# Up projection of the experts: 192 input features contracted as 128 and 64, the 64 on both row halves

**Profile.** One profiled execution on the slowest core, in us unless ns is written; L12 is line 12 of the kernel. 1 busy time (PEld: TensorE's weight loads), 2 busy tenths in 40 slices (PEclk: granted clock), 3 DMA queues, 4 the chain that ended last, 5 costly groups with the idle time before them and its releaser, 6 DMA issues. The chain is left out here.

```text
span 1445.4 us, 53777 instructions
## 1 busy us (share of the span) xinstructions
PE 1292.4 (89%) x22275; PEld 1248.9 (86%) x22275; DVE 891.7 (62%) x1573; ACT 481.5 (33%) x1143; POOL 348.4 (24%) x390
## 2 busy tenths in 40 slices
PE   7899999999999999999999992069999899749993
PEld 6899999999999999999999992069999788629993
DVE  1588898998988889989899881000111485621114
ACT  1234343333333433433334331023433222303331
POOL 0012112122121121121211210277777000041111
PEclk9999999999999999999999996569999887559997
DMA  8677777899966999867999746795555000066992
GB/s 280 240 268 271 262 277 276 280 300 296 316 245 243 292 287 319 292 238 251 295 297 301 291 174 121 163 221 159 159 159 158 12 1 1 1 189 201 274 275 97
DMA packets 196486, 317.25 MB, mean 219 GB/s; under 512 B 140040, under 2 KB 154364, under 8 KB 171868
## 3 DMA queue, kind: packets, MB, share of 16 engines
q1 hardware_dynamic: 184732, 282.75, 61.5%
q0 software_dynamic: 11712, 33.94, 8.3%
HBM read 277.28 MB, written 39.36 MB: 219 GB/s over the span
## 5 line engine op out<-in xcount | busy, mean ns | idle before, releaser
L313 PE MATMUL rows<-ktab,fold_y 128*64 128x98 f32 x12288 | 556.0, 247 | 0.0
L313 PEld LDWEIGHTS rows<-ktab,fold_y 128*64 128x64 f32 x12288 | 534.5, 136 | 0.2 <-issue 0.2
L496 POOL TENSOR_TENSOR power<-token_rows 98x196 f32<-98x196 f32 x192 | 163.7, 853 | 715.5 <-ACT token_rows L449 715.5
L351 PE MATMUL cols<-ktab,fold_x 128*64 128x98 f32 (+1 forms) x6144 | 297.8, 248 | 0.9 <-issue 0.9
L351 PEld LDWEIGHTS cols<-ktab,fold_x 128*64 128x64 f32 (+1 forms) x6144 | 272.1, 124 | 13.5 <-issue 13.5
L385 DVE TENSOR_TENSOR fold_x<-rows,high 128x392 f32<-128x392 f32 x384 | 199.3, 561 | 80.8 <-PE rows L313 74.8
L370 DVE TENSOR_TENSOR fold_y<-image 128x1024 f32<-128x1024 f32 x192 | 233.3, 1215 | 23.9 <-DMA image<-in_x 23.9
L374 DVE TENSOR_TENSOR fold_y<-image 128x1024 f32<-128x1024 f32 x192 | 233.0, 1213 | 0.0
L441 ACT COPY second<-cols 98x196 f32<-98x196 f32 x192 | 61.9, 322 | 405.5 <-PE cols L351 405.5
L655 PE MATMUL bank<-weight,by_sign 128*128 128x192 f32 x864 | 163.3, 348 | 22.9 <-ACT by_sign L853 22.9
L655 PEld LDWEIGHTS bank<-weight,by_sign 128*128 128x128 f32 x864 | 158.2, 265 | 23.6 <-issue 17.7
(11 more groups left out here) (149 smaller groups left out, 799.0 us busy)
## 6 DMA issues: line engine op xcount, KB each, us to landing
image<-in_x SPq DMA_DIRECT2D x192, 1024.0 KB, 5.9
power<-mags SPq DMA_DIRECT2D x28, 514.5 KB
power<-mags SPq DMA_DIRECT2D x56, 257.2 KB
w_fc<-in_w_fc SPq DMA_DIRECT2D x24, 576.0 KB, 4.5
w_proj<-in_w_proj SPq DMA_DIRECT2D x24, 576.0 KB, 5.6
weight<-in_tok_w SPq DMA_DIRECT2D x12, 432.0 KB, 5.4
low<-left_cols SPq DMA_DIRECT2D x192, 4.6 KB
low<-left_rows SPq DMA_DIRECT2D x192, 4.6 KB
```

The source lines that it names most:

```text
L313: mm = nc.tensor.matmul(parity(rows_ps[i][h][m:m + MH, j * U:(j + 1) * U], g), fold_y[:, i, 2 * g + a, q * P + m:q * P + m + MH], ktab[:, ...
L351: mm = nc.tensor.matmul(parity(cols_ps[slot][m:high, t * U:(t + 1) * U], g), fold_x[:, i, 2 * g + a, t * V + m:t * V + high], ktab[:, 2 * ...
L496: ins = nc.gpsimd.tensor_tensor(power2[:, i].rearrange("p (w v) -> p w v", w=2), squares[:, i, :, 0:V], squares[:, i, ::-1, V:U], ALU.add)
```

**Timings so far.**

- time, median of 3: 1446.49 us (1445.57 to 1451.83)
- profiled execution: its time, its span: 1447.22 us, 1445.4 us
- mean granted TensorE clock: 0.924 of full speed
- TensorE busy over the span: 1292.4 us (89%)
- up, all 24 tiles (L1284): 70.8 us, 576 records
- down, all 24 tiles (L1295): 50.6 us, 288 records
- turn, all 24 tiles (L1271): 15.0 us, 96 records
- gelu, all 24 tiles (L1334): 42.3 us, 144 instructions
- w_fc load of a tile: 576 KB, 4.5 us from issue to landing
- w_proj load of a tile: 576 KB, 5.6 us from issue to landing

**Reference program.**

```python
for e in range(N_EXPERTS):                       # 8 experts, H = 192, F = 768
    w = jnp.sum(jnp.where(topk_i == e, topk_w, 0.0), axis=-1)
    he = jax.nn.gelu(x @ Wfc[e] + bfc[e], approximate=True) @ Wproj[e] + bproj[e]
    out = out + w[:, None] * he
```

**Patch.** The weights of `up` are laid out as 128 rows: six blocks of 128x128 for the first 128 features, and three blocks in which rows 0 to 63 hold the last 64 features for chunk m and rows 64 to 127 the same features for chunk m + 3. `turn` writes the last 64 features twice, into partitions 0 to 63 and 64 to 127. `up` goes through three pairs of chunks. The signal to ScalarE is given once for all six chunks, not after three.

```diff
@@ new function, host side
+def expert_rows(w_fc):
+    w = w_fc.reshape(EXPERTS, E, 2, FC // 2, P)
+    first = w[:, 0:P].reshape(EXPERTS, P, FC, P)
+    second = w[:, P:].transpose(0, 2, 1, 3, 4).reshape(EXPERTS, P, FC // 2, P)
+    return np.ascontiguousarray(np.concatenate([first, second], 2))
@@ buffers (REST = E - P = 64)
-        w_fc = sb("w_fc", [EH, XT, 2, FF])
+        w_fc = sb("w_fc", [P, XT, FC + FC // 2, P])
-        features = sb("features", [EH, 2, 2, P])
+        features = sb("features", [P, 2, 2, P])
@@ turn
+                nc.tensor.matmul(bank[q][:, 0:P], slot_rows[:, i, 0:P], ident[:], start=True, stop=True)
                 for h in range(2):
-                    mm = nc.tensor.matmul(bank[q][0:EH, h * P:(h + 1) * P], slot_rows[:, i, h * EH:(h + 1) * EH],
+                    mm = nc.tensor.matmul(bank[q][h * REST:(h + 1) * REST, P:2 * P], slot_rows[:, i, P:E],
                                           ident[:], start=True, stop=True)
@@ up
-                for f in range(FC):
-                    o = bank[2 + 2 * q + f // 3][:, f % 3 * P:(f % 3 + 1) * P]
+                for m in range(FC // 2):
+                    o = [bank[2 + 2 * q + h][:, m * P:(m + 1) * P] for h in range(2)]
                     for h in range(2):
-                        mm = nc.tensor.matmul(o, w_fc[:, i, h, f * P:(f + 1) * P], features[:, q, h],
-                                              start=h == 0, stop=h == 1)
-                    if f % 3 == 2:
-                        mm.then_inc(fc_mm, 1)
+                        nc.tensor.matmul(o[h], w_fc[:, i, h * (FC // 2) + m], features[:, q, 0],
+                                         start=True, stop=False)
+                    for h in range(2):
+                        part = slice(h * REST, (h + 1) * REST)
+                        mm = nc.tensor.matmul(o[h], w_fc[part, i, FC + m], features[part, q, 1],
+                                              start=False, stop=True)
+                mm.then_inc(fc_mm, 1)
@@ gelu (ScalarE)
-                    if f % 3 == 0:
-                        act.wait_ge(fc_mm, 2 * j + f // 3 + 1)
+                    if f == 0:
+                        act.wait_ge(fc_mm, j + 1)
@@ copy_features (VectorE)
-                    dve.wait_ge(fc_mm, 2 * (j - 1))
-                V_.tensor_copy(features[:, q].rearrange("p h n -> p (h n)"), bank[q][0:EH, 0:2 * P])\
+                    dve.wait_ge(fc_mm, j - 1)
+                V_.tensor_copy(features[:, q].rearrange("p h n -> p (h n)"), bank[q][:, 0:2 * P])\
                     .then_inc(feat_copied, 1)
```

More of the change, by code:

```diff
@@ L1077 @@
 WIDE = E + 2
+REST = E - P
 def routing_tables():
@@ L1181, in load @@
                 one = bass.ds(e, 1)
-                sp.dma_start(w_fc[:, i], d["w_fc"][one].rearrange("a p h f -> (a p) h f")).then_inc(w_in[i], 16)
+                sp.dma_start(w_fc[:, i], d["w_fc"][one].rearrange("a p c f -> (a p) c f")).then_inc(w_in[i], 16)
                 sp.dma_start(b_fc[:, i], d["b_fc"][one].rearrange("a p f -> (a p) f")).then_inc(w_in[i], 16)
@@ L1550, in layout @@
         "b_proj": np.asarray(w["L0_ffn_bproj"]),
-        "w_fc": np.ascontiguousarray(np.asarray(w["L0_ffn_Wfc"]).reshape(EXPERTS, 2, EH, FF).transpose(0, 2, 1, 3)),
+        "w_fc": expert_rows(np.asarray(w["L0_ffn_Wfc"])),
         "w_proj": np.ascontiguousarray(
```

**After the run.** Slower: a run takes 1.6% more time than it did.

The changed kernel takes 1468.86 us (median of 4 runs, 1467.95 to 1471.44) beside 1446.03 us of the kernel before on the same chip: 1.0165 times as long, 95% interval 1.0135 to 1.0194. It is slower by some 23 us, where 10 us less had been forecast.

The account below looks back on a forecast made before the run. TensorE was taken to pace the stage of the experts, with transfers the floor after the change; 7.2 us from about 18 steady passes and 3.4 from six end passes, summed as 10 us, gave 1436.5 us, range 1430 to 1443.

Parts of the forecast that it names:

- TensorE sets the pace of the stage, 5.07 us a tile without idle time: Stage of the experts: up 2.68, turn 0.43 and down 1.96 us follow without idle time, 5.07 us per tile of 128 slots.
- The pairs on opposite row halves overlap: In up, paired 64-row matmuls overlap, at an estimated 0.26 us a pair, from image-stage matmuls running three at a time.
- Up becomes 6 x 0.223 + 3 x 0.26 = 2.12 us: Up: six full matmuls at 0.223 us plus three pairs at 0.26 give 2.12 us, 0.56 less a tile.
- Turn stays near 0.43 us, since its two half-width matmuls go to opposite column halves: Turn, between up and down: writing the last 64 features twice leaves its time near 0.43 us.
- The later signal of the six chunks costs nothing: After up: one signal delays the gelus, but over two microseconds of other matmuls stand behind them.
- The transfers need 4.6 to 4.7 us of each pass and will set its floor: Queues busy 0.91 to 0.93 of each 5.07 us; about 18 steady passes should settle at 4.65 to 4.7 us.
- a pass of 4.51 us: Expert-stage pass over one tile with 0.56 us saved, below what the transfers need; TensorE alone would gain 13.4 us.
- The gains of the single passes, 7.2 and 3.4 us: About 18 steady passes gain 0.40 us each, 7.2 us; six at the ends gain 0.56 each, 3.4 us, perhaps less.
- On the other side, if the halves did not overlap: 1449 us: Up stays 12 matmuls; later signal and slower turn cost 0.1 us a tile; chances 0.24 within 0.5%, 0.04 slower.

**Why the prediction was wrong.**

The main cause of the measured 23 us: the change makes TensorE go from one shape of its array (all rows and columns, two row halves, two column halves) to another eight times for each of the 24 tiles, each time at about 0.19 us, 1.5 us a tile; the overlap that it buys, two 64-row matmuls at once on opposite row halves, gives back 0.65 us. The pass over a tile went from 5.07 to 5.93 us, and the price shows in no wait: the engine's records are unbroken, only their starts lie further apart, and the weight load that is otherwise done ahead starts late.

One price fits all five kernels. Take 5.07 us for the pass before and 0.66 off for three pairs at once:

| kernel | changes of shape a tile | pairs at once | pass, us | price of a change, us |
|---|---|---|---|---|
| changed | 8 | 3 | 5.93 | 0.19 |
| changed, full matmuls grouped ahead of the pairs | 4 | 3 | 5.14 | 0.18 |
| the same, turn without column halves | 2 | 3 | 4.80 | 0.195 |
| changed, both of a pair on the same rows | 8 | 0 | 6.58 | 0.19 |
| before, six matmuls shortened to 64 rows | 12 | 0 | 7.37 | 0.19 |

Step by step, as the forecast had it:

- *TensorE sets the pace of the stage, 5.07 us a tile without idle time.* Right: it has no idle time in the steady passes before or after.
- *The pairs on opposite row halves overlap.* Right: the two start 7 ns apart, and with both on the same rows the kernel took 1485.8 us instead of 1468.9. A pair of 128-column matmuls costs 0.22 us, not the 0.26 that was estimated from the image stage's leftovers; that term was too dear by 0.12 us a tile.
- *Up becomes 6 x 0.223 + 3 x 0.26 = 2.12 us.* This is the step that failed. It summed matmuls as if each cost the same whatever stood before it. Up took 3.09 us: the matmuls' own 2.0 and the changes. With the full matmuls moved ahead of the pairs, and nothing else, up took 2.30 us and the kernel 1446.6, 0.9992 (0.9951 to 1.0034) of the time before.
- *Turn stays near 0.43 us, since its two half-width matmuls go to opposite column halves.* This failed for the same reason. They do overlap (they start 6 to 7 ns apart), but turn took 0.79 us: it is entered and cut in two by a change, and down after it starts with a third. With the pairs grouped and a full-width second matmul in turn, which leaves out the second copy of the last 64 features, two of these three were gone: that gave 0.34 us a tile and brought the kernel from 1446.6 to 1437.8 us.
- *The later signal of the six chunks costs nothing.* Right as far as the runs show: it stayed in the kernel with grouped matmuls, which took 1446.6 us. In the changed kernel the six gelus of a tile run from 1354.70 to 1356.36 us, and the down that needs them starts only at 1361.30.
- *The transfers need 4.6 to 4.7 us of each pass and will set its floor.* The need was put too high, and the floor was never reached: the fastest pass of any run, 4.80 us, lies above it. With the same bytes in the new layout the transfers were busy for 0.89 of those 4.80 us, 4.3 us, and for 0.72 of the changed kernel's 5.93, also 4.3. Up's weights, now 128 rows of 4.6 KB in place of 96 of 6.1 KB, landed in 3.8 us instead of 4.5, and in 3.9 with the grouped matmuls, whose pass of 5.14 us is near the old one. Whether a pass of 4.51 us would have been held up is open. (The gains of the single passes, 7.2 and 3.4 us, add up to 10.6 and were rounded to 10.)
- *On the other side, if the halves did not overlap: 1449 us.* The side was right and the reason was not: they overlapped, and the kernel was slower still.

A hint stood in the trace of the kernel before. The overlap had been read there from eight small matmuls of the image stage, of 196 columns on four row groups, which start at 605.46 us. They took 0.115 us each, where four at once should have come to 0.35 over 4, 0.09. The missing part was put down to a poor overlap. The next group starts here:

```profile
606.31 1.57 PE L351 MATMUL cols<-ktab,fold_x 128*64 128x98 f32 x32
```

So the eight last 0.85 us from start to start. Each row group has two of them, four records of 0.16 us, 0.65 in all; the 0.2 us left over are the size of one change of shape.

Beside the price at full clock there is one at the stage's start, which the forecast left out: it priced all 24 tiles at the upper clock. With 0, 2 or 4 changes a tile TensorE had its upper clock (2.4 GHz, from 1.2) some 7 to 8 us after the first turn; with 8 it took 21 us, and 25 with 8 and no overlap. That is about 5 us of the loss: the first three passes took 7.9 us more, 2.6 of it the 0.86 each. That the changes of shape are what held the clock back was not tested apart from the time that they take.

**What to carry to other kernels.**

Packing two short contractions onto opposite row halves does halve their time, but every crossing between packed and full matmuls, and between packed rows and packed columns, costs about 0.19 us here, nearly as much as the 0.22 us that one pair of 128-column float32 matmuls saves. Count the crossings of one pass in program order before counting matmuls: put all packed ones of a pass together, keep stray half-width matmuls out of the rest, and pack only where the groups between crossings are long. When a busy engine gets slower with no wait in sight, compare the starts of its records, and see whether its weight loads still run ahead.

**What the runs showed of the hardware that was not expected.**

- A change between 96 and 128 rows of a full-width matmul is free (the kernel before does it between up and turn, where four records still take 0.43 us, 0.11 each); one from 96 to 64 rows costs 0.19 us, and so does one from 128 columns of weights to two halves of 64, about 0.17 to 0.19.
- At the lower clock the price is higher but not doubled: in the first passes of the changed kernel a group of two full matmuls, four records, took 1.15 us from start to start (1292.97 to 1294.12) where four records of 0.213 are 0.85, so 0.30 us a change instead of 0.19.
- A TensorE that is busy without a break by its records can be kept at the lower clock: with 12 changes a tile the granted clock was 0.50 until 1322 us and on average 0.91 to 0.94 in the stretches shown after 1340, where the kernel before held 1.00. Which property of the work does this is open; it was not tried apart from the number of changes.
